# Four copies of loaded tiles in the edge stages, and a node pass that gathers from two tables instead of one

## The chip, the cores and the metric

The kernel runs on one core of one Trainium2 chip. The metric is the device time of one execution, in microseconds (us). The engines are named as in the profile: PE is the matrix engine (PEld its weight loads), DVE the vector engine, ACT the scalar engine, POOL the GpSimd engine, SP the sync engine, which here only issues transfers. ACT and POOL issue transfers too.

## The reference

Two graph layers on 50,000 nodes with 256 features and 12,500 edges that are sorted by destination:

```python
def sage(h, Wl, b, Wr):                       # layer 0, used twice
    agg = segment_sum(h[src], dst, n) * inv_deg[:, None]
    return agg @ Wl.T + b + h @ Wr.T
h = relu(sage(x, W1l, b1, W1r))               # 256 -> 512
x = layernorm(x + sage(h, W2l, b2, W2r))      # 512 -> 256
...
edge_emb = (relu(raw @ W_e1.T + b_e1) @ W_e2.T + b_e2) * (polarity + 0.01) @ W_le.T + b_le
aggr = segment_sum(relu(x[src] + edge_emb), dst, n)
h = (x + aggr) @ W_g1.T + b_g1
x = layernorm(x + relu(layernorm(h) * ln_g + ln_b) @ W_g2.T + b_g2)
```

## The kernel before

At most 12,500 nodes receive an edge, so sums over edges are kept in short tables with one row per edge (EPAD = 12,544) and one last row, number EPAD, for all nodes without an edge. `slot_tab` gives each node the row that is its own. Every float32 product is made of three products of rounded parts (`_hi`, `_lo`), in `product`, lines 143, 144 and 146; line 152 (`turned`) is the transpose on PE.

The program is a chain of stages with a barrier between them:

1. `setup` loads and splits the weights and fills the tables' last rows.
2. `edge0`, 49 batches of 256 edges: POOL gathers x[src] (L421) and scatters the slots (L425); PE transposes; DVE makes a running sum by destination (the scans, L497 and L507); PE multiplies by W1l; DVE scales and adds the bias (L525). ACT stores x[src] as it came in `xs_tab` (L471), and the result p1 twice: in `p1_tab` (L475) and in the first 512 columns of `pq_tab` (L476).
3. `edge1`, 49 batches: POOL gathers the slot of each source node (L598), then its row of `p1_tab` (L607). SP loads x[src] again (L584), PE transposes it (stage `turn_x`), transposes p1 (`turn_p`), adds the product with W1r (`h`). ACT applies the relu, DVE scans, and PE multiplies by W2l (`q`). The result q2 goes to columns 512 to 767 of `pq_tab`.
4. `dense1`, 98 groups of 512 nodes: POOL gathers one row of `pq_tab`, 768 columns, for each node (L787, four gathers of 128 rows in a group), adds the q2 part to x (`add_x`, L795) and computes the inverse root for the norm (`root`, L800, L802). PE makes h and z, ACT and DVE split the relu and do the layer norm. The x of the next layer goes to `x1_tab`.
5. `edge2`, 49 batches: the edge network, the message and the sum, into `agg_tab`.
6. `dense2`, 98 groups, the second node pass.

Each engine runs its own list of stages by `pipelined`, in a loop that is unrolled for 8 items. A pair (stage, lag) means that in step i the engine does that stage for item i - lag, in the order of the list; an engine does everything in that order and waits where a semaphore isn't there yet:

```python
    peeled(range(head))
    with eng.Fori(head // TURN, tail // TURN) as turn:
        for i in range(TURN):
            for stage, lag in stages:
                stage(turn + (i - lag) // TURN, (i - lag) % TURN)
```

`ring(n, ...)` makes n copies of a tile that items use in turn, `upto(k, u, back)` is the semaphore value at which item i - back is done, and `landed(k, u, before)` the value at which the transfer into this copy has landed, `before` uses ago. All loaded tiles of the stages edge0 to edge2 and of dense1 have two copies before. Tile names have a prefix by stage in the profile, without numbers: e_ for edge0, edge1 and edge2, d_ for dense1, f_ for dense2. `p_tab` in rows is `p1_tab`, `x_tab` is `x1_tab`.

The loop of POOL in dense1, whose order matters below:

```python
            def gather(k, u):
                pool.wait_ge(slot_in[u], landed(k, u))
                pool.wait_ge(h_ps, upto(k, u, 2, KH))
                pool.wait_ge(xb_ok, upto(k, u, 2))
                for j in range(J):
                    pool.sem_inc(waited, 1)
                    pool.indirect_dma_start(out=pq[u][:, j, :], ..., in_=pq_tab, ...)
...
            pipelined(pool, NG, [(add_x, 1), (root, 3), (gather, 0)])
```

## Time and profile before

| | |
|---|---|
| time, median of 3 runs (lowest to highest) | 3688.32 us (3687.47 to 3689.69) |
| the profiled execution's own time | 3669.97 us |
| its span | 3668.2 us |
| mean granted clock of PE | 0.953 of full speed |
| PE busy | 3163.0 us, 86% |
| DVE, ACT, POOL busy | 62%, 45%, 55% |
| moved by transfers | 599.56 MB, mean 163 GB/s |

The spans of the stages, read off the first and last instructions on their tiles: edge0 about 41 to 401 us, edge1 401 to 839, dense1 839 to 2411, edge2 2411 to 2656, dense2 2656 to 3668. A row of a profile view tells of a group of instructions how long they ran and how long their engine had been idle ahead of them, with the instruction that ended the idle time (`<-`). "issue" stands for idle time in which nothing that the profile shows was waited for.

### The profile page before, as it was taken

To read this page: it belongs to the slowest core of one execution; us is meant where nothing else is said; L and a number is where in the kernel's file an instruction comes from. 1 tells how busy PE (TensorE), PEld (TensorE's weight loads), DVE (VectorE), ACT (ScalarE), POOL (GpSimd) and SP (SyncE) were. 2 spreads that over 40 slices of the span, in tenths; PEclk is the share of its full clock that TensorE was granted. 3 is DMA by queue.
4 is the path that set the end of the run, shared out by engine and by line. 5 is a ranking of instruction groups with operands and counts; after the bars stand their busy time and mean duration, and the time that the engine had idled before them with its cause. 6 is when DMAs were issued, how large, how long until landed. Compare 5 with 4: busy or idle time off the path is not lost. (4 is left out here: it accounts for less than half of the span.)

```text
span 3668.2 us, 69799 instructions
## 1 busy us (share of the span) xinstructions
PE 3163.0 (86%) x22651; PEld 2919.2 (80%) x22651; DVE 2262.0 (62%) x5287; ACT 1654.2 (45%) x2794; POOL 2003.9 (55%) x1972
## 2 busy tenths in 40 slices
PE   3666588987998988999998999978779999999997
PEld 2445588887888887888888888867779999999997
DVE  4666467774555555555555555556557777777776
ACT  0000133332333333333333333334459888888887
POOL 3655455544444444445544554434367777777774
PEclk7888799998999999999999999989989999999999
DMA  5878545544555555555555545545565555555553
GB/s 140 241 238 248 164 139 147 147 124 157 168 169 169 164 160 165 173 170 164 170 164 168 173 158 165 161 126 165 153 139 162 163 156 162 156 163 163 155 162 107
DMA packets 293646, 599.56 MB, mean 163 GB/s; under 512 B 89162, under 2 KB 167376, under 8 KB 293456
## 3 DMA queue, kind: packets, MB, share of 16 engines
q0 software_dynamic: 73696, 257.08, 26.3%
q10 hardware_dynamic: 94864, 192.70, 14.3%
q1 hardware_dynamic: 124896, 147.06, 13.5%
q8 instruction: 141, 2.31, 0.2%
q14 instruction: 49, 0.40, 0.0%
HBM read 403.50 MB, written 193.18 MB: 163 GB/s over the span
## 5 line engine op out<-in xcount | busy, mean ns | idle before, releaser
L858 ACT ACTIVATE d_hT_hi<-d_psH 128x512 fp32r<-128x512 f32 x392 | 234.8, 599 | 907.8 <-PE d_psH L146 907.8
L795 POOL TENSOR_TENSOR d_xb<-d_pq,d_x 128x1024 f32<-128x1024 f32 x98 | 232.5, 2372 | 601.7 <-DMA d_pq<-pq_tab,d_slot 343.5
L787 POOL DMA_INDIRECT d_pq<-pq_tab,d_slot x392 | 398.8, 1017 | 203.1 <-issue 127.3
L1167 POOL DMA_INDIRECT f_ag<-agg_tab,f_slot x392 | 398.9, 1018 | 168.4 <-issue 154.0
L887 DVE SCALAR_TENSOR_TENSOR d_hT_lo<-d_psH,d_hT_hi 128x512 fp32r<-128x512 f32 x392 | 270.8, 691 | 349.1 <-ACT d_hT_hi L858 347.8
L143 PE MATMUL d_psZ<-w2r_hi,d_hT_hi 128*128 128x256 f32 x1568 | 386.8, 280 | 0.0
L144 PE MATMUL d_psZ<-w2r_lo,d_hT_hi 128*128 128x256 f32 x1568 | 386.7, 279 | 0.0
L152 PE MATMUL d_psH<-ident,d_pq 128*128 128x128 f32 x1568 | 249.6, 284 | 140.3 <-DMA d_pq<-pq_tab,d_slot 119.3
L143 PE MATMUL d_psH<-d_xT_hi,w1r_hi 128*128 128x512 f32 x784 | 355.9, 454 | 0.0
L152 PEld LDWEIGHTS d_psH<-ident,d_pq 128*128 128x128 f32 x1568 | 193.3, 145 | 186.9 <-issue 132.5
L144 PE MATMUL d_psH<-d_xT_lo,w1r_hi 128*128 128x512 f32 x784 | 319.3, 407 | 0.0
L898 DVE TENSOR_TENSOR d_zs<-d_psZ,d_xb 128x512 f32<-128x512 f32 x196 | 135.5, 691 | 297.0 <-PE d_psZ L146 295.4
L143 PEld LDWEIGHTS d_psZ<-w2r_hi,d_hT_hi 128*128 128x128 f32 x1568 | 294.4, 188 | 9.1
L144 PEld LDWEIGHTS d_psZ<-w2r_lo,d_hT_hi 128*128 128x128 f32 x1568 | 294.0, 188 | 8.6
L1296 DVE TENSOR_TENSOR f_os<-f_psO,f_x 128x512 f32<-128x512 f32 x196 | 133.8, 683 | 197.1 <-PE f_psO L146 186.9
L146 PE MATMUL d_psH<-d_xT_hi,w1r_lo 128*128 128x512 f32 x784 | 254.1, 406 | 0.0
L146 PE MATMUL d_psZ<-w2r_hi,d_hT_lo 128*128 128x256 f32 x1568 | 248.0, 279 | 0.0
L1257 ACT ACTIVATE f_o<-f_os,f_o_shift,f_o_rs 128x256 f32<-128x256 f32 x392 | 203.9, 592 | 87.2 <-POOL f_o_shift L1179 87.2
L1177 POOL TENSOR_TENSOR f_u_rs<-f_u_ve,minus_half 128x4 f32<-128x4 f32 x98 | 180.7, 1844 | 88.3 <-DVE f_u_ve L1320 88.3
L865 ACT ACTIVATE d_x<-d_zs,d_shift,d_rs 128x256 f32<-128x256 f32 x392 | 203.0, 591 | 20.3 <-POOL d_shift L802 20.2
L146 PEld LDWEIGHTS d_psZ<-w2r_hi,d_hT_lo 128*128 128x128 f32 x1568 | 212.0, 188 | 0.0
L144 PE MATMUL f_psO<-wg_lo,f_hT_hi 128*128 128x256 f32 x784 | 206.1, 284 | 0.0
(192 smaller groups left out, 9453.1 us busy)
## 6 DMA issues: line engine op xcount, KB each, us to landing
d_x<-in_x SPq DMA_DIRECT2D x98, 512.0 KB
x_tab<-d_x ACTq DMA_DIRECT2D x98, 512.0 KB, 6.0
f_x<-x_tab SPq DMA_DIRECT2D x98, 512.0 KB, 6.2
out_rows<-f_o ACTq DMA_DIRECT2D x98, 512.0 KB, 3.4
p_tab<-e_p ACTq DMA_DIRECT2D x49, 512.0 KB
pq_tab<-e_p ACTq DMA_DIRECT2D x49, 512.0 KB
e_line<-in_dst_line SPq DMA_DIRECT2D x144, 128.5 KB
xs_tab<-e_xs ACTq DMA_DIRECT2D x49, 256.0 KB, 3.5
```

Source lines behind the costliest of these rows:

```text
L143: pe.matmul(ps, left(0, k), right(0, k), start=(fresh and k == 0), stop=False, skip_group_check=skip)
L144: pe.matmul(ps, left(0, k), right(1, k), start=False, stop=False, skip_group_check=skip)
L146: final = pe.matmul(ps, left(1, k), right(0, k), start=False, stop=(k == n_k - 1), skip_group_check=skip)
L152: return pe.matmul(ps, tile, ident, start=fresh, stop=closed, is_transpose=True, skip_group_check=True)
L787: pool.indirect_dma_start(out=pq[u][:, j, :], out_offset=None, in_=pq_tab, in_offset=at(slot[u][:, j:j + 1]), bounds_check=bound, oob_is_e ...
L795: pool.tensor_tensor(xb[u][:], pq[u][:, :, HID:HID + D], x[u][:], ALU.add).then_inc(xb_ok, 1)
L858: act.activation(hT[0][u][:, m, :], psH[m % 2][:], ACT.Relu).then_inc(h_hi, 1)
L865: final = act.activation(x1[u][:, j, :], zs[u][:, j, :], ACT.Identity, bias=shift[u][:, j:j + 1], scale=rs[u][:, j:j + 1])
L887: dve.scalar_tensor_tensor(out=hT[1][u][:, m, :], in0=psH[m % 2][:], scalar=0.0, in1=fl(hT[0][u][:, m, :]), op0=ALU.max, op1=ALU.subtract) ...
L1167: pool.indirect_dma_start(out=ag[u][:, j, :], out_offset=None, in_=agg_tab, in_offset=at(slot[u][:, j:j + 1]), bounds_check=bound, oob_is_ ...
L1177: pool.tensor_tensor(rs[u][:], ve[u][:], minus_half[:], ALU.pow).then_inc(rooted[n], 1)
L1257: final = act.activation(result[u][:, j, :], total[u][:, j, :], ACT.Identity, bias=shift[u][:, j:j + 1], scale=rs[u][:, j:j + 1])
```

## The change

Tables: `xs_tab` (x[src], one row per edge) becomes `xT_tab`, stored transposed, 256 rows of 12,544 columns. `pq_tab` is gone: p1 is stored once, in `p1_tab`, and q2 in its own `q2_tab`.

edge0: four copies of the loaded tiles, of the sum and of the inverse degree. ACT copies the transposed x out of PSUM (`keep_xT`) and stores that; the scan reads the copy in SBUF instead of PSUM. One p1 store of the two is gone. The orders of PE and DVE are new.

edge1: SP loads the transposed x, so PE's `turn_x` is gone and ACT and DVE split the loaded tile itself. Four copies. POOL gathers p1 one item later than the slots. PE's lags fall from (q 8, turn_p 2, turn_x 1, h 2) to (turn_p 1, h 1, q 4).

dense1: four copies of x, slot and gathered rows; instead of four gathers of 768 columns a group has four of 512 columns (p1) and four of 256 (q2), before and behind `add_x`.

edge2: four copies; new lags. dense2 is unchanged.

```diff
 def edge0(...)
-            pipelined(pe, NB, [(p, 4), (turn_rank, 2), (turn_x, 1)])
+            pipelined(pe, NB, [(turn_x, 0), (turn_rank, 1), (p, 4)])
...
+            def keep_xT(k, u):
+                act.wait_ge(x_ps, upto(k, u))
+                act.wait_ge(s_ok, upto(k, u, 4, KD))
+                act.wait_ge(xT_out[u], landed(k, u, 1, ring=4))
+                act.activation(xT[u][:], ps_x[u][:].rearrange("p (c n) -> p c n", c=KD),
+                               ACT.Identity).then_inc(xT_ok, 1)
...
-                act.dma_start(by_part(item_rows(pq_tab[:, 0:HID], k, u, BATCH)), p1[u][:]).then_inc(p1_out[u], 16)
...
-            pipelined(act, NB, [(store_xs, 1), (store_p1, 5), (hi, 3)])
+            pipelined(act, NB, [(keep_xT, 1), (store_xT, 2), (hi, 3), (store_p1, 6)])
...
-            pipelined(dve, NB, [(rows, 5), (scan, 2), (ranks, 1), (lo, 3)])
+            pipelined(dve, NB, [(ranks, 1), (scan, 2), (inverse, 2), (lo, 3), (rows, 5)])
...
 def edge1(...)
-            pipelined(sp, NB, [(load_xs, 1), (load_idx, 0), (load_line, 2)])
+            pipelined(sp, NB, [(load_idx, 0), (load_x, 0), (load_line, 0)])
...
-            pipelined(pool, NB, [(gather_slot, 0), (gather_p1, 0)])
+            pipelined(pool, NB, [(gather_slot, 0), (gather_p1, 1)])
...
-            pipelined(pe, NB, [(q, 8), (turn_p, 2), (turn_x, 1), (h, 2)])
+            pipelined(pe, NB, [(turn_p, 1), (h, 1), (q, 4)])
...
-            pipelined(act, NB, [(store_q2, 9), (relu, 4), (x_hi_, 2), (s_hi_, 6)])
+            pipelined(act, NB, [(x_hi_, 0), (relu, 1), (s_hi_, 3), (store_q2, 6)])
...
-            pipelined(dve, NB, [(x_lo_, 0), (rows, 6), (s_lo_, 4), (keeps, 2), (scan, 2)])
+            pipelined(dve, NB, [(x_lo_, 0), (keeps, 1), (scan, 2), (s_lo_, 3), (rows, 5)])
...
 def dense1(...)
-        x = ring(2, "x", ROWS)
-        slot = ring(2, "slot", [P, J], I32)
-        pq = ring(2, "pq", [P, J, HID + D])
+        x = ring(4, "x", ROWS)
+        slot = ring(4, "slot", [P, J], I32)
+        pg = ring(4, "pg", [P, J, HID])
+        qg = ring(4, "qg", ROWS)
...
+            def gather_p1(k, u):
+                pool.wait_ge(slot_in[u], landed(k, u, ring=4))
+                pool.wait_ge(h_ps, upto(k, u, 4, KH))
...
+            def gather_q2(k, u):
+                pool.wait_ge(slot_in[u], landed(k, u, ring=4))
+                pool.wait_ge(xb_ok, upto(k, u, 4))
...
-            pipelined(pool, NG, [(add_x, 1), (root, 3), (gather, 0)])
+            pipelined(pool, NG, [(gather_p1, 0), (add_x, 2), (gather_q2, 0), (root, 4)])
...
 def edge2(...)
-            pipelined(pe, NB, [(mlp1, 0), (mlp2, 1), (turn_back, 2)])
+            pipelined(pe, NB, [(turn_back, 7), (mlp1, 0), (mlp2, 1)])
...
-            pipelined(act, NB, [(message, 3), (r_hi_, 1), (rp_hi_, 0), (agg_, 4), (store, 4)])
+            pipelined(act, NB, [(message, 4), (rp_hi_, 0), (store, 9), (r_hi_, 2), (agg_, 8)])
...
-            pipelined(dve, NB, [(scan, 4), (keeps, 2), (scaled, 0), (r_lo_, 2), (rp_lo_, 1)])
+            pipelined(dve, NB, [(rp_lo_, 4), (scaled, 0), (r_lo_, 5), (keeps, 6), (scan, 8)])
```

POOL's row of instructions in dense1, two groups of it in the middle of the stage, before. The number behind a tile's name is its copy; a gather counts as DMA, x4 are four in a row:

```order
L787 DMA d_pq0<-pq_tab,d_slot0 128x768 x4
L795 TENSOR_TENSOR d_xb0<-d_pq0,d_x0 128x1024
L800 TENSOR_TENSOR d_rs0<-d_ve0,minus_half 128x4
L802 TENSOR_TENSOR d_shift0<-d_shift0,d_rs0 128x4
L787 DMA d_pq1<-pq_tab,d_slot1 128x768 x4
L795 TENSOR_TENSOR d_xb1<-d_pq1,d_x1 128x1024
```

The same engine and place now:

```order
L799 DMA d_pg0<-p1_tab,d_slot0 128x512 x4
L816 TENSOR_TENSOR d_xb0<-d_qg2,d_x2 128x1024
L808 DMA d_qg0<-q2_tab,d_slot0 128x256 x4
L821 TENSOR_TENSOR d_rs0<-d_ve0,minus_half 128x4
L823 TENSOR_TENSOR d_shift0<-d_shift0,d_rs0 128x4
L799 DMA d_pg1<-p1_tab,d_slot1 128x512 x4
```

Before, `add_x` stands right behind the gather whose rows it adds; now it adds the rows of two items ago, and eight gathers stand in a group instead of four.

POOL's row in edge1, before, where a gather of p1 stands right behind the gather of the slots that it reads:

```order
L598 DMA e1_slot0<-slot_tab,e1_idx0 128x1 x2
L607 DMA e1_pg0<-p1_tab,e1_slot0 128x512 x2
L598 DMA e1_slot1<-slot_tab,e1_idx1 128x1 x2
L607 DMA e1_pg1<-p1_tab,e1_slot1 128x512 x2
L598 DMA e1_slot0<-slot_tab,e1_idx0 128x1 x2
```

And now:

```order
L616 DMA e1_slot2<-slot_tab,e1_idx2 128x1 x2
L625 DMA e1_pg1<-p1_tab,e1_slot1 128x512 x2
L616 DMA e1_slot3<-slot_tab,e1_idx3 128x1 x2
L625 DMA e1_pg2<-p1_tab,e1_slot2 128x512 x2
L616 DMA e1_slot0<-slot_tab,e1_idx0 128x1 x2
```

The gather of p1 has moved behind the slot gather of the next item; it reads slots that were asked for one step earlier.

## Rows read from the trace of the kernel before

**Rows 1.** Stages by window: busy us of each engine (instructions), granted clock, DMA share, GB/s
```profile
37.00:401.00 364.00, 231.34 (x882) 171.56 (x882) 223.06 (x445) 32.14 (x50) 205.45 (x196) 0.82 0.76 231
401.00:839.00 438.00, 368.24 (x2940) 358.61 (x2940) 286.50 (x491) 128.46 (x147) 216.58 (x196) 0.94 0.45 133
839.00:2411.00 1572.00, 1413.41 (x9408) 1272.34 (x9408) 845.01 (x1668) 530.55 (x883) 752.59 (x686) 0.97 0.51 165
2411.00:2656.00 245.00, 200.15 (x1568) 188.16 (x1568) 152.29 (x293) 109.70 (x245) 102.78 (x98) 0.97 0.56 158
2656.00:3668.00 1012.00, 944.98 (x7840) 925.08 (x7840) 736.98 (x2352) 853.36 (x1470) 724.49 (x784) 0.98 0.56 153
```

**Rows 2.** Tile views: ns of one, min/median/max, and first to last start in us
```profile
L421 POOL DMA_INDIRECT e_xs<-in_x,e_idx x98: 1004/1044/1484, 41.5 to 375.8; - x98
...
L607 POOL DMA_INDIRECT e_pg<-p_tab,e_slot x98: 993/1002/2037, 409.1 to 804.0; - x98
...
L795 POOL TENSOR_TENSOR d_xb<-d_pq,d_x x98: 2336/2373/2401, 852.1 to 2379.5; 128x1024 f32<-128x1024 f32 x98
...
L985 POOL DMA_INDIRECT e_xg<-x_tab,e_idx x98: 994/1000/1388, 2413.7 to 2644.1; - x98
```

**Rows 3.** Waits of PE in dense1: us in total, times, longest
```profile
PE d_psH L152 <- DMA d_pq<-pq_tab,d_slot: 119.3, 71, 5.5
...
PE d_psH L152 <- issue: 21.0, 8, 3.2
...
PE d_psT L152 <- DMA d_x<-in_x: 8.7, 1, 8.7
```

**Rows 4.** Groups in dense1, POOL: busy us, mean ns | idle before
```profile
L787 POOL DMA_INDIRECT d_pq<-pq_tab,d_slot x391 | 397.8, 1017 | 165.3 <-issue 127.3 <-PE d_psH L146 37.9
...
L800 POOL TENSOR_TENSOR d_rs<-d_ve,minus_half 128x4 f32<-128x4 f32 x98 | 102.3, 1044 | 31.9 <-DVE d_ve L912 31.6
```

**Rows 5.** Timeline of POOL in dense1: start us, us, [idle before]
```profile
1546.94 0.20 POOL L802 TENSOR_TENSOR d_shift<-d_shift,d_rs 128x4 f32<-128x4 f32 x1
1547.84 1.08 POOL L787 DMA_INDIRECT d_pq<-pq_tab,d_slot  x1 [0.71 <-issue]
1549.22 1.00 POOL L787 DMA_INDIRECT d_pq<-pq_tab,d_slot  x1 [0.30 <-issue]
```

**Rows 6.** Groups in edge0, POOL
```profile
L421 POOL DMA_INDIRECT e_xs<-in_x,e_idx x98 | 103.9, 1060 | 141.4 <-DMA e_idx<-idx_tab 88.5 <-PE e_ps_x L152 26.3 <-issue 26.2
L425 POOL DMA_INDIRECT slot_tab<-e_idx x98 | 101.6, 1036 | 29.9 <-issue 28.0 <-DMA e_idx<-idx_tab 1.2 <-DMA xs_tab<-e_xs 0.6
```

**Rows 7.** DMA view of edge0, ACT's queue: packets, MB, share of 16 engines
```profile
q10 hardware_dynamic: 39896, 64.09, 50.7%
```

**Rows 8.** Timeline of edge1, PE's weight loads
```profile
605.70 0.19 PEld L143 LDWEIGHTS e_ps_h<-e_xT_hi,w1r_hi 128*128 128x128 f32 x1
...
608.53 0.19 PEld L143 LDWEIGHTS e_ps_q<-w2l_hi,e_sT_hi 128*128 128x128 f32 x1
...
612.60 0.86 PEld L152 LDWEIGHTS e_ps_h<-ident,e_pg 128*128 128x128 f32 x8 [1.18 <-issue]
...
613.43 0.47 PEld L152 LDWEIGHTS e_ps_x<-ident,e_xs 128*128 128x128 f32 x4
```

**Rows 9.** Timeline of edge1, DVE and POOL
```profile
605.45 1.23 DVE L710 TENSOR_TENSOR e_sT_lo<-e_sT,e_sT_hi 128x1024 fp32r<-128x1024 f32 x1 [0.16 <-ACT e_sT_hi L671]
...
605.56 1.99 POOL L607 DMA_INDIRECT e_pg<-p_tab,e_slot  x1 [2.24 <-PE e_ps_h L152]
...
607.14 2.75 DVE L704 TENSOR_TENSOR_SCAN e_sT<-e_keep,e_sT,e_hT 128x256 f32<-128x256 f32 x4
...
607.86 1.00 POOL L607 DMA_INDIRECT e_pg<-p_tab,e_slot  x1 [0.30 <-issue]
```

**Rows 10.** Timeline of edge2, PE's weight loads at the start of two batches
```profile
2499.89 0.19 PEld L143 LDWEIGHTS e_ps_r<-e_rp_hi,we_hi 65*128 65x128 f32 x1 [0.84 <-ACT e_rp_hi L1036]
...
2504.68 0.19 PEld L143 LDWEIGHTS e_ps_r<-e_rp_hi,we_hi 65*128 65x128 f32 x1 [1.02 <-ACT e_rp_hi L1036]
```

More of the change, by code:

```diff
@@ L361, in _, with edge0 @@
             mm.then_inc(folded, 1)
[L364 removed]
+def edge0(nc, A, W, B, ident, idx_tab, inv_deg, slot_tab, xT_tab, p1_tab):
     ctx = ExitStack()
@@ L383, in edge0 @@
         ps_p = [ps("ps_p0", T * HID), ps("ps_p1", T * HID)] * (TURN // 2)
-        idx_in, line_in, xs_in = S.two("idx_in"), S.two("line_in"), S.two("xs_in")
-        slot_put, xs_out, p1_out = S.two("slot_put"), S.two("xs_out"), S.two("p1_out")
+        idx_in, line_in, xs_in = S.ring("idx_in", 4), S.ring("line_in", 4), S.ring("xs_in", 4)
+        slot_put, xT_out, p1_out = S.ring("slot_put", 4), S.ring("xT_out", 4), S.two("p1_out")
         ones_ok, waited, keep_ok, rank_ok, rank_ps = (sem(n) for n in (
             "ones_ok", "waited", "keep_ok", "rank_ok", "rank_ps"))
-        x_ps, s_ok, s_hi, s_lo, inv_ok, p_ps, p1_ok = (sem(n) for n in (
-            "x_ps", "s_ok", "s_hi", "s_lo", "inv_ok", "p_ps", "p1_ok"))
+        x_ps, xT_ok, s_ok, s_hi, s_lo, inv_ok, p_ps, p1_ok = (sem(n) for n in (
+            "x_ps", "xT_ok", "s_ok", "s_hi", "s_lo", "inv_ok", "p_ps", "p1_ok"))
         block = ctx.enter_context(nc.Block())
@@ L500, in scan @@
             def scan(k, u):
-                dve.wait_ge(x_ps, upto(k, u))
-                dve.wait_ge(s_hi, upto(k, u, 2))
-                dve.wait_ge(s_lo, upto(k, u, 2))
+                dve.wait_ge(keep_ok, upto(k, u))
+                dve.wait_ge(xT_ok, upto(k, u))
+                dve.wait_ge(s_hi, upto(k, u, 4))
+                dve.wait_ge(s_lo, upto(k, u, 4))
                 dve.wait_ge(s_ok, upto(k, u, 1, KD))
@@ L609, in gather_p1 @@
                                             bounds_check=slot_bound, oob_is_err=False).then_inc(pg_in[u], 16)
[L611 removed]
+            pipelined(pool, NB, [(gather_slot, 0), (gather_p1, 1)])
         @block.tensor
         def _(pe):
[L615 to L622 removed]
             def turn_p(k, u):
[L625 removed]
+                pe.wait_ge(pg_in[u], landed(k, u, 0, T, ring=4))
                 pe.wait_ge(h_ok, upto(k, u, 2))
@@ L746, in dense1 @@
         psZ = [ps("psZ0", J * D), ps("psZ1", J * D)] * (TURN // 2)
-        x_in, slot_in, pq_in, x1_out = S.two("x_in"), S.two("slot_in"), S.two("pq_in"), S.two("x1_out")
+        x_in, slot_in, pg_in, qg_in = (S.ring(n, 4) for n in ("x_in", "slot_in", "pg_in", "qg_in"))
+        x1_out = S.two("x1_out")
         waited, xT_ps, xT_hi, xT_lo, h_ps, h_hi, h_lo = (sem(n) for n in (
@@ L940, in edge2 @@
         ps_a = [ps("ps_a0"), ps("ps_a1")] * (TURN // 2)
-        idx_in, line_in, raw_in, xg_in, agg_out = (S.two(n) for n in (
-            "idx_in", "line_in", "raw_in", "xg_in", "agg_out"))
+        idx_in, line_in, raw_in, xg_in = (S.ring(n, 4) for n in ("idx_in", "line_in", "raw_in", "xg_in"))
+        agg_out = S.two("agg_out")
         waited, line_ok, keep_ok, rp_ok, rp_hi, rp_lo, r_ps, r_hi, r_lo = (sem(n) for n in (
```

243 lines of the change are left out of this document (120 added, 123 removed).

## The prediction

> **What bounds the kernel now.** The page gives PE 86% of the span, so I first cut the span into its stages and read each by itself [rows 1]. The reader should see how different they are. Dense2, which the change leaves alone, keeps PE busy 945 of 1012 us. In dense1 it is 1413 of 1572, in edge2 200 of 245, in edge1 368 of 438, in edge0 231 of 364, and there the granted clock is 0.82 and DMA 0.76. So no single engine fills the edge stages; they are chains of waits. The tile views give each stage's period from the first and last start of an instruction [rows 2]. Two gathers stand in an edge batch, so 1.3 us is taken off ahead of dividing by 48 intervals: edge0 (375.8 - 41.5 - 1.3) / 48 = 6.94 us, edge1 (804.0 - 409.1 - 1.3) / 48 = 8.20, edge2 (2644.1 - 2413.7 - 1.3) / 48 = 4.77. Dense1 is (2379.5 - 852.1) / 97 = 15.75 us a group. Then the waits: in dense1 PE waits 119.3 + 21.0 + 8.7 = 149 us in all, 1.52 us a group, nearly all for the gathered rows [rows 3]. What PE needs there is thus 15.75 - 1.52 = 14.2 us at the clock of that stage.
>
> The question for each stage is the same: with the latencies covered by four copies, which engine's own work is then the longest?
>
> **Dense1.** The change removes nothing from PE, DVE or ACT. It takes away the wait for landing, since rows are now asked for up to four groups ahead. But it doubles the gathers, and a gather's price on POOL does not fall with its row: 1.00 to 1.04 us is the median for rows of 1 KB and of 2 KB [rows 2], and 1.017 the mean for rows of 3 KB [rows 4]. Between two gathers in a row lie 0.30 us, and the first gather behind a computation starts after 0.71 us [rows 5]. From the group's whole idle time I take the mean of that first gap: 165.3 us less the three gaps of 0.30 in each of 98 sets of four (88.2) leave 77 us for 98 first gathers, 0.79 each [rows 4]. In the new order each set of four stands behind a computation. POOL's group is then
>
> - eight gathers, 8 x 1.017 = 8.14
> - six gaps of 0.30 and two of 0.79 = 3.38
> - add_x 2.37 [rows 2]
> - root 1.04 + 0.20 [rows 4, 5], and small gaps, 0.2
>
> together 15.3 us. That is more than PE's 14.2, and 0.45 less than the 15.75 of now. POOL becomes the bound of dense1, and of PE's 1.52 us only 0.45 come back: 0.45 x 97 = 44 us. I checked whether POOL would also wait: add_x of item i - 2 wants the sum of item i - 4, which follows add_x two steps before; root wants the variance of i - 4; gather_p1 wants h of i - 4. All are two or more steps old if POOL is the slowest. Bounds: if both first gaps were 0.30, 14.4 (gain 131); if POOL lost a further 0.9 us a group to waits, 16.2 (loss 44). I take 15.3, since every term has a row.
>
> **Edge0.** Removed: the wait for indices (88.5 us) and for PE (26.3) ahead of the gathers [rows 6], since an index tile is free four batches later. POOL then does four transfers a batch, (103.9 + 101.6) / 49 = 4.19 us, and the "issue" gaps (26.2 + 28.0) / 49 = 1.11, so 5.30. I add 0.15 for gathers that meet a subtraction of DVE more often (below): 5.45. DVE has 223.06 / 49 = 4.55 us a batch and fits under it, as does PE (4.7 at a clock of 0.82) [rows 1]. DMA: 0.76 x 364 / 49 = 5.65 us of all 16 engines a batch now. ACT's queue is 50.7% of 359 us, 3.71 us a batch, for 1,280 KB [rows 7]; without the second store of p1, 768 KB, it is about 2.2, so 4.15 in all, a share of 0.76 as now. Hidden, then, but if it were not, 5.65 is the upper end from this side. ACT's new copy, 0.6 us a batch, lies in an engine that is busy 32 of 364 us [rows 1]. Gain (6.94 - 5.45) x 48 = 71 us; ends 5.3 (79) and 6.2 (36), the second if one more wait per batch remains.
>
> **Edge1.** PE's own work in a batch is h, 608.53 - 605.70 = 2.83; q, 612.60 - 1.18 - 608.53 = 2.89; turn_p, 613.43 - 612.60 = 0.83 [rows 8]; turn_x (0.45) goes. Sum 6.55 at full clock; the clock in this stage and in dense2 is 0.94 to 0.98 [rows 1], so 6.7, and 0.1 for small waits: 6.8. POOL no longer waits for slots between two gathers; its four transfers are 216.58 / 49 = 4.42 and four gaps of 0.3, 5.6. DVE has 286.50 / 49 = 5.85 [rows 1]. PE is the bound. I followed the loop of h, relu, s_hi, s_lo and q through the new lags: s_lo of item i - 3 ends about 7.3 us after the start of PE's step i, and q of it begins at 10.4, so 3 us are left. Gain (8.20 - 6.8) x 48 = 67, and 4 more for a shorter drain (q trails by 4 items instead of 8): 71; ends 7.4 (38) and 6.6 (81).
>
> **Edge2.** From one batch's start to the next are 4.79 us with 1.02 idle, so 3.77 of work [rows 10]. DVE has 152.29 / 49 = 3.1, ACT 2.2 and its issues, POOL 2.6 [rows 1]. I take 3.95 with a clock near 0.98 and some waits for stores: (4.77 - 3.95) x 48 = 39, less 5 for a longer fill (rp_lo of item 0 now stands behind the loads of items 0 to 3 on DVE and SP): 34; ends 3.8 (42) and 4.4 (13).
>
> **A lock between DVE and POOL.** One gather took 1.99 us instead of 1.00: it began while DVE subtracted two SBUF tiles. Another, wholly inside four scans that also read two SBUF tiles, took 1.00 [rows 9]. So a subtraction costs POOL up to 1 us when they meet, and a scan nothing. This matters since edge0's scan now reads SBUF instead of PSUM, as does edge1's x_lo. For x_lo the end is 0.7 us a batch on POOL in edge1, 6.3, still under PE. The Trainium skill, "SBUF — State Buffer", section "SBUF: two separate sides", says that a DVE operation with two SBUF inputs and a GpSimd operation that reads SBUF take a port pair that they share exclusively, for the whole instruction. By that rule the two scans would lock POOL out in every batch of edge0, and the row of the subtraction agrees with it while the row inside the scans does not; the sum goes by the rows.
>
> **Sum.** 44 + 71 + 71 + 34 = 220 us off the profiled execution of 3669.97 us, so 3450. The median of the runs shown is 18 us above that execution; the difference is taken from the median: 3688 - 220 = 3468 us.
>
> **Rivals.**
> 1. The edge stages give half. They are chains; if a wait that I have not found takes each period half-way back, 88 of 176 us are lost and the time is 3556. For it speaks that DVE (5.85) and PE (6.7) lie close in edge1; against it, that each has four copies. 0.17.
> 2. POOL in dense1 waits as well. At 16.2 us a group dense1 loses 44 instead of gaining: 3468 + 88 = 3556. For it: POOL becomes the longest list and has waits of three kinds in it. 0.12.
> 3. PE stays the bound in dense1. The gathers cost less than their rows say, 14.3 us a group or less, 97 us more: 3371. Against it: no gather in four stages has a median under 1.00. 0.07.
> 4. The scans of edge0 do lock POOL: two of about 0.73 us each give 5.45 + 1.46 = 6.9, and edge0 keeps its time: 3539. 0.06.
> 5. Slower than before: the gathers in dense1 get dearer because up to four groups of them are outstanding, so that POOL has to wait for room. 176 us come from the edge stages, so dense1 has to lose more than that, 1.8 us a group: 17.6, or each of the eight gathers 0.28 us dearer than in the sum. At 0.4 dearer, 18.5 us, the time is 3688 - 176 + 267 = 3779. For it: the wait for landing grew to 5.5 us [rows 3]; against it: DMA's share is 0.51 [rows 1]. 0.04.
> 6. The change is hidden altogether: only if dense1 loses just what the edges gain. 0.02.
>
> **How the numbers follow.** The forecast has 0.52. It and its own ends (every stage's ends can't come together; half of them, up or down) give 3420 to 3530. Rivals 1, 2 and 4 lie at 3539 to 3556 with 0.35 together, and 3 at 3371. The range reaches from 3400 to 3570 and leaves out about 0.06 of rival 3, 0.06 of rivals 5 and 6, and the tails. A difference of 0.2% (7.4 us) can be told from no change here. Faster 0.93, same 0.02, slower 0.05.
>
> **What would show it.** In dense1: the period of add_x 15.3 us, POOL busy 11.8 us a group with no wait longer than a gap, PE now waiting for gathered rows or for DVE behind add_x about 1 us a group. In edge0 no wait for e_idx and a period near 5.45; in edge1 PE idle under 0.2 us a batch, no transposes of x; in edge2 the waits for e_rp_hi gone. The forecast is wrong where the gathers' price changes with their size or number, or where an edge stage shows a new wait of over 0.5 us a batch.

## The result, and the profile after

The changed kernel takes 3573.12 us, the median of four runs (3567.70 to 3580.36); the kernel before took 3689.01 us on the same chip (3687.47 to 3699.57). The ratio is 0.9681, with a 95% interval of 0.9656 to 0.9707. So the change made the kernel faster by 116 us; I had forecast 220 us, and the time lies 3 us above the upper end of my range. One run of a later kernel, the one with both gains, took 5279.80 us at a granted clock of 0.669 and is left out of every figure below; all other runs agree with those of the same kernel within 1.1%.

The profiled execution has a span of 3565.7 us, 102.5 less than that of before. Cut into the same stages as [rows 1]:

```profile
36.00:340.00 304.00, 201.93 (x882) 154.91 (x882) 226.75 (x443) 61.22 (x99) 220.12 (x196) 0.87 0.72 192
340.00:689.00 349.00, 323.06 (x2744) 322.22 (x2744) 279.45 (x491) 122.43 (x147) 252.47 (x196) 0.97 0.59 167
689.00:2257.00 1568.00, 1410.05 (x9408) 1274.10 (x9408) 810.07 (x1666) 507.83 (x882) 1147.56 (x1078) 0.96 0.63 165
2257.00:2552.00 295.00, 228.21 (x1568) 220.44 (x1568) 146.36 (x295) 104.49 (x245) 119.03 (x98) 0.83 0.46 132
```

The tile views that answer to [rows 2]:

```profile
L428 POOL DMA_INDIRECT e_xs<-in_x,e_idx x98: 1007/1045/1470, 39.5 to 315.1; - x98
...
L625 POOL DMA_INDIRECT e_pg<-p_tab,e_slot x98: 994/1001/1909, 350.8 to 655.9; - x98
...
L816 POOL TENSOR_TENSOR d_xb<-d_qg,d_x x98: 2333/2392/2412, 718.4 to 2228.4; 128x1024 f32<-128x1024 f32 x98
...
L1006 POOL DMA_INDIRECT e_xg<-x_tab,e_idx x98: 992/998/2790, 2260.4 to 2530.7; - x98
```

With periods worked out as in the prediction (first to last start, less 1.3 us for a second gather, by 48; dense1 by 97):

| stage | period before | forecast | after | stage's length before, after | gain forecast | gain |
|---|---|---|---|---|---|---|
| edge0 | 6.94 | 5.45 | 5.71 | 364, 304 | 71 | 60 |
| edge1 | 8.20 | 6.8 | 6.33 (PE's 6.45) | 438, 349 | 71 | 89 |
| dense1 | 15.75 | 15.3 | 15.57 | 1572, 1568 | 44 | 4 |
| edge2 | 4.77 | 3.95 | 5.60 | 245, 295 | 34 | -50 |

Dense2 is as before (1013 us against 1012). The gains add to 103 us, the difference of the spans. Of the 117 us that are missing from my sum, 84 lie in edge2, which became slower than it had been, 40 in dense1 and 11 in edge0; edge1 gave 18 more. A stage's length also holds its start and its end, and these cost what the periods don't show. By its period dense1 gained (15.75 - 15.57) x 97 = 17 us; but its first `add_x`, now two items behind the gathers, starts 28 us after the stage's first instruction instead of 12. In edge2 the period accounts for 40 of the 50 us; the rest is its end, 23 us from the last gather on instead of 13.

**Edge2.** The waits of the stage (total us, times, longest):

```profile
DVE e_rp L1094 <- DMA e_pol<-pol_tab: 132.4, 48, 4.2
POOL e_xg L1006 <- PE e_ps_e L151: 102.1, 34, 6.7
...
PE e_ps_e L148 <- DVE e_r_lo L1103: 47.8, 27, 3.2
```

DVE waits in 48 of 49 batches for the polarity, which SP loads. A tile that has four copies should have been there long before. The timeline of DVE and SP over one batch (start, duration, what it is, idle time before it) shows why it is not:

```profile
2402.86 0.41 DVE L1110 TENSOR_TENSOR e_keep<-e_line 128x256 f32<-128x256 int32 x1
...
2403.49 0.36 SPq L986 DMA_DIRECT2D e_line<-in_dst_line  x1
...
2404.06 0.36 SPq L975 DMA_DIRECT2D e_idx<-idx_tab  x1
...
2404.60 0.33 SPq L991 DMA_DIRECT2D e_raw<-in_edge_t  x1
2405.03 0.34 SPq L992 DMA_DIRECT2D e_pol<-pol_tab  x1
2407.21 0.42 DVE L1094 TENSOR_TENSOR e_rp<-e_raw,e_pol 65x256 f32<-65x256 f32 x1 [2.32 <-DMA e_pol<-pol_tab]
2407.55 0.68 DVE L1103 SCALAR_TENSOR_TENSOR e_r_lo<-e_ps_r,e_r_hi 128x512 fp32r<-128x512 f32 x1
```

SP's list is `load_idx` 0, `load_raw` 0, `load_line` 2. The line of item i - 2 may be loaded when `keeps` of item i - 6 is done, and DVE does exactly that one in its own step i. So SP issues the raw and the polarity of item i + 1 only behind DVE's `keeps` of step i, they land 2.2 us after the issue, and DVE stands idle for them in every batch. The four copies of the line are spent on the lags: 2 on SP and 6 on DVE leave none over, and the wait for the line holds every load that stands behind it in SP's list. With PE waiting for DVE's `r_lo`, its granted clock in this stage is 0.83, against 0.97 before [rows 1].

**Dense1.** POOL's timeline over one group, which answers to [rows 5]:

```profile
1501.10 0.20 POOL L823 TENSOR_TENSOR d_shift<-d_shift,d_rs 128x4 f32<-128x4 f32 x1
1501.93 1.08 POOL L799 DMA_INDIRECT d_pg<-p_tab,d_slot  x1 [0.63 <-issue]
1503.31 1.00 POOL L799 DMA_INDIRECT d_pg<-p_tab,d_slot  x1 [0.30 <-issue]
...
1507.54 2.39 POOL L816 TENSOR_TENSOR d_xb<-d_qg,d_x 128x1024 f32<-128x1024 f32 x1 [0.63 <-DVE d_zs L919]
1510.09 1.01 POOL L808 DMA_INDIRECT d_qg<-q_tab,d_slot  x1 [0.15 <-POOL d_xb L816]
...
1516.16 0.20 POOL L823 TENSOR_TENSOR d_shift<-d_shift,d_rs 128x4 f32<-128x4 f32 x1
```

A steady group takes 1516.16 - 1501.10 = 15.06 us, and 0.63 of that is a wait ahead of `add_x`, though `add_x` wants the sum of a group that lies two further back. Once in eight groups the same wait is 4.5 to 7.1 us long, a while after PE had stood still at the place where the unrolled loop of eight items begins anew. The median step of `add_x` is 15.06 us, and the nine steps at such places are 18.9 to 21.5. The timeline of one of them:

```profile
1442.74 0.67 PE L157 MATMUL d_psH<-ident,d_pg 128*128 128x128 f32 x4 [3.20 <-issue]
...
1446.83 0.59 PE L148 MATMUL d_psH<-d_xT_hi,w1r_hi 128*128 128x512 f32 x1 [2.56 <-issue]
...
1462.33 2.40 POOL L816 TENSOR_TENSOR d_xb<-d_qg,d_x 128x1024 f32<-128x1024 f32 x1 [6.29 <-DVE d_zs L919]
```

Two rows of dense1's waits: the second is that of `add_x`, the first is a longer one that stands behind it:

```profile
ACT d_x L886 <- POOL d_shift L823: 507.1, 90, 21.5
...
POOL d_xb L816 <- DVE d_zs L919: 114.7, 80, 10.0
```

ACT waits in 90 groups, 5.6 us each, for POOL's `root` ahead of its norm. This wait closes a ring that I had not followed. ACT does `norm` of item i - 3 in its step i, but POOL does `root` of i - 3 last in its step i + 1. Behind `norm` in ACT's list stands `x_hi` of item i, from which come DVE's `x_lo`, PE's h and z, DVE's sum, and for that sum POOL's `add_x` waits. So PE runs on POOL's heels, and what PE loses at its loop's end can't be caught up. So far this is a reading of the lists and the waits; the norm at lag 4, below, tests it.

**Edge0.** The groups that answer to [rows 6] (busy us, mean ns, idle before):

```profile
L434 POOL DMA_INDIRECT slot_tab<-e_idx x98 | 110.5, 1127 | 29.9 <-issue 27.4 <-PE e_ps_x L157 1.5 <-DMA e_idx<-idx_tab 0.9
L428 POOL DMA_INDIRECT e_xs<-in_x,e_idx x98 | 109.7, 1119 | 66.4 <-DMA e_idx<-idx_tab 37.9 <-issue 27.5 <-PE e_ps_x L157 0.6
```

The waits for indices and for PE are gone but for one at the start (36.7 of the 37.9 us). But a transfer takes 1.12 us on POOL in the mean, where it took 1.05.

### The profile page after: what moved, and what is told of

Read it like the earlier page. It is cut to its first block and busy times, and to the rows that moved or that the text cites. A ratio compares the mean times of both kernels' runs of the same rounds, so it can differ in the third digit from the quotient of the medians.

```text
span 3565.7 us, 70243 instructions
## 1 busy us (share of the span) xinstructions
PE 3112.6 (87%) x22455; PEld 2899.2 (81%) x22455; DVE 2219.3 (62%) x5287; ACT 1648.6 (46%) x2843; POOL 2466.4 (69%) x2364
## 5 line engine op out<-in xcount | busy, mean ns | idle before, releaser
L799 POOL DMA_INDIRECT d_pg<-p_tab,d_slot x392 | 398.3, 1016 | 199.5 <-issue 159.7
L879 ACT ACTIVATE d_hT_hi<-d_psH 128x512 fp32r<-128x512 f32 x392 | 222.7, 590 | 525.8 <-PE d_psH L151 525.8
L808 POOL DMA_INDIRECT d_qg<-q_tab,d_slot x392 | 393.0, 1002 | 104.7 <-issue 92.6
L901 DVE TENSOR_TENSOR d_xT_lo<-d_psT,d_xT_hi 128x1024 fp32r<-128x1024 f32 x98 | 119.9, 1224 | 448.1 <-ACT d_xT_hi L871 448.1
L157 PE MATMUL d_psH<-ident,d_pg 128*128 128x128 f32 x1568 | 245.9, 281 | 118.1 <-DVE d_hT_lo L908 88.9
L908 DVE SCALAR_TENSOR_TENSOR d_hT_lo<-d_psH,d_hT_hi 128x512 fp32r<-128x512 f32 x392 | 260.2, 683 | 114.0 <-ACT d_hT_hi L879 111.7
L157 PEld LDWEIGHTS d_psH<-ident,d_pg 128*128 128x128 f32 x1568 | 190.3, 144 | 163.1 <-DVE d_hT_lo L908 73.2
L816 POOL TENSOR_TENSOR d_xb<-d_qg,d_x 128x1024 f32<-128x1024 f32 x98 | 234.1, 2388 | 115.8 <-DVE d_zs L919 114.7
```

The source lines that it names most:

```text
L157: return pe.matmul(ps, tile, ident, start=fresh, stop=closed, is_transpose=True, skip_group_check=True)
L799: pool.indirect_dma_start(out=pg[u][:, j, :], out_offset=None, in_=p1_tab, in_offset=at(slot[u][:, j:j + 1]), bounds_check=bound, oob_is_e ...
L808: pool.indirect_dma_start(out=qg[u][:, j, :], out_offset=None, in_=q2_tab, in_offset=at(slot[u][:, j:j + 1]), bounds_check=bound, oob_is_e ...
L816: pool.tensor_tensor(xb[u][:], qg[u][:], x[u][:], ALU.add).then_inc(xb_ok, 1)
L879: act.activation(hT[0][u][:, m, :], psH[m % 2][:], ACT.Relu).then_inc(h_hi, 1)
L908: dve.scalar_tensor_tensor(out=hT[1][u][:, m, :], in0=psH[m % 2][:], scalar=0.0, in1=fl(hT[0][u][:, m, :]), op0=ALU.max, op1=ALU.subtract) ...
```

## Experiments

Each kernel is compared with the kernel before on its own chip. The medians of the kernel before were 3673.41, 3663.66 and 3676.69 us for the three sets of four kernels. The ratios given are not quite those of the medians. The runs of one kernel differ by 0.1 to 0.3%, and so I read an edit's worth in a stage from the stage's period.

### Edge2: which wait is the bound?

Theory A: the new lags make SP's loads wait for DVE. Rival B: whatever the loads do, another ring of the stage (PE, ACT, DVE) holds it, as it did before.

```diff
-            pipelined(sp, NB, [(load_idx, 0), (load_raw, 0), (load_line, 2)])
+            pipelined(sp, NB, [(load_idx, 0), (load_raw, 0), (load_line, 4)])
```

> The changed kernel, with one number changed in edge2: SP loads the destination line of item i - 4 in its step i instead of item i - 2. Theory A: edge2 is slower than before because of a loop through SP. SP's load of line i - 2 waits for the comparison of item i - 6, which DVE does in its own step i; the loads of raw and pol for item i + 1 stand behind that wait, and DVE's step i + 1 starts with them, so their landing of over 2 us is in every batch. With lag 4 the wait is two DVE steps old: period of the gathers from 5.6 to about 4.0 us, the stage from 295 to about 215 us, total 3573 - 80 = 3493. Theory B: edge2 is slow for another reason (more outstanding transfers, the half clock of PE): the stage stays over 280 us, total over 3560.

Measured: 3533.50 us, ratio 0.9619 (0.9593 to 0.9646). Edge2's period fell from 5.60 to 4.71 us, where I had expected 4.0. So the wait for the line did cost 0.89 us a batch, and it was not the whole. The waits of the stage now:

```profile
DVE e_rp L1094 <- DMA e_pol<-pol_tab: 91.3, 45, 5.4
POOL e_xg L1006 <- PE e_ps_e L151: 61.5, 28, 5.8
```

DVE still waits for the polarity. Either the lags hold it by a second ring, or something that is no matter of order does. The next kernel puts all orders of this stage back, and keeps the four copies:

```diff
-            pipelined(sp, NB, [(load_idx, 0), (load_raw, 0), (load_line, 2)])
+            pipelined(sp, NB, [(load_raw, 0), (load_line, 1), (load_idx, 1)])
-            pipelined(pe, NB, [(turn_back, 7), (mlp1, 0), (mlp2, 1)])
+            pipelined(pe, NB, [(mlp1, 0), (mlp2, 1), (turn_back, 2)])
-            pipelined(act, NB, [(message, 4), (rp_hi_, 0), (store, 9), (r_hi_, 2), (agg_, 8)])
+            pipelined(act, NB, [(message, 3), (r_hi_, 1), (rp_hi_, 0), (agg_, 4), (store, 4)])
-            pipelined(dve, NB, [(rp_lo_, 4), (scaled, 0), (r_lo_, 5), (keeps, 6), (scan, 8)])
+            pipelined(dve, NB, [(scan, 4), (keeps, 2), (scaled, 0), (r_lo_, 2), (rp_lo_, 1)])
```

> The changed kernel with the lists and lags of all engines of edge2 as they were before, but with four copies of the tiles. Theory A (the copies alone bring little, the chain of stages sets the period): edge2 takes 235 to 250 us as before, total 3573 - 50 = 3523. Theory B (the two copies were what held edge2 before): period under 4.3 us, stage under 220 us, total under 3500.

Measured: 3482.29 us, ratio 0.9478 (0.9452 to 0.9504). The period is 3.73 us on POOL and 3.83 on PE, while the kernel before had 4.77 with the same orders and two copies. So the copies alone bring what I had forecast for this stage and a little more; the new orders took it away and 0.8 us beyond.

The second ring, as I then read it from the trace of the kernel with the line at lag 4: raw lands; behind `scaled` DVE does `r_lo` of five items ago; PE's `mlp2` waits for that; POOL's gather, one item short of the raw's, waits for `mlp2`; SP's `load_idx` waits for that gather to land; and the raw that stands behind `load_idx` is the one three items on. Three steps in about 14.1 us, 4.71 each. If that is so, it is enough to put the raw ahead of the indices in SP's list, with the indices one item later:

```diff
-            pipelined(sp, NB, [(load_idx, 0), (load_raw, 0), (load_line, 2)])
+            pipelined(sp, NB, [(load_raw, 0), (load_idx, 1), (load_line, 4)])
```

> The changed kernel, only SP's list in edge2 is (load_raw 0), (load_idx 1), (load_line 4) instead of (load_idx 0), (load_raw 0), (load_line 2). Theory A (with load_line at lag 4 the stage is held by a ring of three steps: raw lands, DVE's r_lo behind it, PE's mlp2, POOL's gather, its landing, SP's load_idx, and behind that the next raw; 3 x 4.71 = 14.1 us): with raw ahead of load_idx the ring has four steps and 14.1 / 4 = 3.5 us, so PE's 3.8 decides, total about 3482. Theory B (the wait is the landing of raw itself, or DVE's order, whatever SP does): period stays at 4.7, total 3533.

Measured: 3476.59 us, ratio 0.9499 (0.9473 to 0.9526), period 3.64 us on POOL and 3.74 on PE. Its tile view and its waits:

```profile
L1006 POOL DMA_INDIRECT e_xg<-x_tab,e_idx x98: 994/1000/2138, 2267.9 to 2443.8; - x98
```
```profile
POOL e_xg L1006 <- PE e_ps_e L151: 36.6, 32, 1.3
...
DVE e_rp L1094 <- DMA e_pol<-pol_tab: 19.1, 13, 4.6
```

DVE's wait for the polarity has fallen from 132.4 to 19.1 us in the whole stage, and comes 13 times instead of 48. Theory A stands, with two rings, both through SP's list. The new lags of the other engines are no worse than the old ones (the stage takes 209 us with them and 211 with the old, from dense1's last instruction to dense2's first); all of the loss was in the orders and lags of SP's three loads. PE's granted clock in the stage was 0.95, against 0.83 in the changed kernel: the low clock went with the waits.

### Dense1: POOL's own list, or the ring through ACT's norm?

```diff
-            pipelined(act, NG, [(relu((0, 1)), 1), (norm, 3), (x_hi, 0), (store_x1, 3), (relu((2, 3)), 1)])
+            pipelined(act, NG, [(relu((0, 1)), 1), (norm, 4), (x_hi, 0), (store_x1, 4), (relu((2, 3)), 1)])
```

> The changed kernel, with the layer norm and its store on ACT in dense1 one item later (lag 4 instead of 3), as late as POOL's root. Theory A: ACT waits in each group for POOL's root of item i - 3 ahead of its split of x, so PE can't run ahead of POOL, and the stall of PE at each loop end (some 5.7 us once in 8 groups) is handed on to POOL, which is the bound. With lag 4 PE is a step ahead and POOL's list runs without the long waits: period of add_x 15.6 to about 15.1, total 3573 - 45 = 3528. Theory B: the stall reaches POOL by another way (two copies of xb, h and z): no change, 3573 within 10.

Measured: 3481.45 us, ratio 0.9473 (0.9447 to 0.9499), period 14.64 us, where I had expected 15.1. That is 0.93 us a group less, 90 us in the stage, for one number in two places of a list; the whole kernel gained 76 us of it by the ratios. ACT's wait for POOL, in the stretch from 900 to 2000 us, fell from 352.1 to 49.7 us:

```profile
ACT d_x L886 <- POOL d_shift L823: 49.7, 13, 5.8
```

On POOL the gap ahead of `add_x` is gone:

```profile
1501.27 1.00 POOL L799 DMA_INDIRECT d_pg<-p_tab,d_slot  x1 [0.30 <-issue]
1502.29 2.42 POOL L816 TENSOR_TENSOR d_xb<-d_qg,d_x 128x1024 f32<-128x1024 f32 x1
1504.87 1.01 POOL L808 DMA_INDIRECT d_qg<-q_tab,d_slot  x1 [0.16 <-issue]
```

So POOL's own list is no longer than 14.6 us, and my 15.3 was too much.

The rival was that eight gathers instead of four are what dense1 suffers from. One table as before, with four copies:

```diff
-            pipelined(pool, NG, [(gather_p1, 0), (add_x, 2), (gather_q2, 0), (root, 4)])
+            pipelined(pool, NG, [(add_x, 2), (root, 3), (gather, 0)])
...
+                act.dma_start(by_part(item_rows(pq_tab[:, 0:HID], k, u, BATCH)), p1[u][:]).then_inc(p1_out[u], 16)
```

> The changed kernel with one table of 768 columns and four gathers in dense1's group, as before, but four copies; p1 is stored twice in edge0 again, and POOL's list is add_x 2, root 3, gather 0. Theory A (dense1 is bound by POOL's eight gathers now): POOL's group falls to about 9.7 us, PE is the bound, period of add_x about 14.5 instead of 15.6, so -105 us in dense1; edge0 gets the second p1 store back, 0 to +30: total 3470 to 3500. Theory B (PE's stall at the loop end and its chain are the bound in any case): period over 15.2, total over 3535.

Measured: 3547.58 us, ratio 0.9664 (0.9636 to 0.9692), period 15.44 us. I had expected 14.5 us if the gathers were the bound. Half of them are gone, and 0.13 us came of it. POOL now stands idle ahead of the root, 5.5 us in the median; the row shown is one just behind PE's loop end, where it is longest:

```profile
1451.86 1.04 POOL L814 TENSOR_TENSOR d_rs<-d_ve,minus_half 128x4 f32<-128x4 f32 x1 [12.48 <-DVE d_ve L926]
1452.98 0.20 POOL L816 TENSOR_TENSOR d_shift<-d_shift,d_rs 128x4 f32<-128x4 f32 x1
1453.89 1.08 POOL L801 DMA_INDIRECT d_pq<-pq_tab,d_slot  x1 [0.71 <-issue]
```

Here I had made a wait of my own: with `root` at lag 3 ahead of the gather, the gather of new rows stands behind a variance that DVE has only just made, and PE then waits for the rows. So this run says only that the gathers' number was not the bound of the changed kernel as it stood. Edge0's period was 5.69 us with the second store of p1, as against 5.71 without it: in the steady stage that store is hidden. The stage's end is not wholly so: edge1's first gather of p1 came at 362.5 us, and at 352.2 to 356.8 in the three kernels of the same set with one store.

The fair test takes the norm's wait away first. The first kernel puts the two gains together: the norm at lag 4, and edge2's orders of before, as shown above. The second also goes back to one table, with p1 stored twice and POOL's list in an order in which nothing is fresh. Only the new lines for dense1 are shown:

```diff
+            pipelined(act, NG, [(relu((0, 1)), 1), (norm, 4), (x_hi, 0), (store_x1, 4), (relu((2, 3)), 1)])
...
+            pipelined(pool, NG, [(gather, 0), (add_x, 2), (root, 4)])
```

> The changed kernel with the two separate gains together: in edge2 the orders and lags of before on all five engines (four copies kept), and in dense1 ACT's norm and store_x1 at lag 4. If the two causes lie in different stages and don't meet, the differences add: the first alone took 3482 and the second 3481 where the changed kernel's ratio would give 3556, so 74 and 75 us, and this gives 3407 (ratio 0.927). If the one had only moved idle time that the other also uses, it gives more than 3430.

> As the kernel with both gains, but p1 and q2 again side by side in one table of 768 columns, four gathers a group instead of eight, p1 stored twice; POOL's list in dense1 is the gather, add_x of two groups ago, root of four groups ago, and ACT's norm has lag 4, so nothing in POOL's list waits for something fresh. POOL's own work is then 4 x 1.017 + 3 x 0.30 + 0.79 + 2.37 + 1.24 = 9.4 us a group. Theory A (the eight gathers are what is left once ACT's norm is late enough): the period falls from 14.6 to PE's 14.2 or below, 40 to 60 us less than the kernel with both gains. Theory B (the loop of PE, DVE and ACT holds dense1, the gathers are hidden): the period stays at 14.6 within 0.1, the same time. Edge0 should stay at 5.7, since the second store of p1 was hidden in the earlier run.

Measured: with both gains 3388.49 us (three runs), ratio 0.9261 (0.9228 to 0.9293), dense1 at 14.60 us; with one table besides 3383.50 us, ratio 0.9242 (0.9216 to 0.9268), dense1 at 14.60 us too. The gains add: I had expected 0.927. And four gathers fewer are worth nothing that can be measured, even now. The groups of POOL between 900 and 2000 us with eight gathers, which answer to [rows 4]:

```profile
L799 POOL DMA_INDIRECT d_pg<-p_tab,d_slot x300 | 305.2, 1017 | 128.0 <-issue 114.6 <-PE d_psH L151 12.6 <-DVE d_zs L919 0.9
L808 POOL DMA_INDIRECT d_qg<-q_tab,d_slot x301 | 301.9, 1003 | 80.9 <-issue 80.7
L816 POOL TENSOR_TENSOR d_xb<-d_qg,d_x 128x1024 f32<-128x1024 f32 x75 | 180.2, 2402 | 3.3 <-DVE d_zs L919 1.5
```

POOL has work or its fixed gaps nearly all the time: it is full, and a steady group is about 14.45 us. With four gathers it is not, and there the steady group is PE's, which has no idle time between two ends of its loop. Two neighbouring groups in the middle of a pass:

```profile
1438.21 2.40 POOL L809 TENSOR_TENSOR d_xb<-d_pq,d_x 128x1024 f32<-128x1024 f32 x1 [4.18 <-DVE d_zs L912]
...
1452.15 2.40 POOL L809 TENSOR_TENSOR d_xb<-d_pq,d_x 128x1024 f32<-128x1024 f32 x1 [4.34 <-DVE d_zs L912]
```

1452.15 - 1438.21 = 13.94 us, which is also the median of all 97 steps. (The 14.04 in the expectation of the last kernel is the step just behind a loop's end.) That both kernels have a mean of 14.60 is by two different routes. With four gathers it is PE's 13.94 and nine steps at the ends of its loop, of 21.4 to 23.1 us. With eight it is nearly all POOL's: 14.45, a step of 15.8 in every eleventh group, where the gap ahead of one gather is 1.64 us instead of 0.30, and 14.9 at the end of POOL's own loop; a single step, of 19.4 us, has more of PE's loop end in it. So theory B had the number, 14.6, but not the reason, since the eight gathers are not hidden; theory A had the right bound for eight gathers, but left out what PE's loop ends cost with four.

### The loop's end

```diff
-TURN = 8
+TURN = 16
```

> The changed kernel, with TURN 16 instead of 8: the loops of all engines in all stages are unrolled for 16 items instead of 8, so that an engine comes to its loop's end half as often. Theory A (in dense1 the 5 to 7 us that POOL's add_x waits once in eight groups come from the loop's end, where PE stands still for 3 to 6 us, and cost 0.52 us of the 15.57 us of a group): period 15.3 us, dense1 25 us shorter, and in dense2 PE's idle time of the kind issue about half. Theory B (the stall has to do with items, such as late rows, not with the loop's end): period 15.57, or the stall comes at other places as often.

Measured: 3544.30 us, ratio 0.9635 (0.9599 to 0.9670), dense1's period 15.13 us instead of 15.57: 42 us of the stage, more than the 25 that half of the stalls would be. There are 3 loop ends instead of 9, since the part ahead of the loop grew as well, and PE has no idle time of the kind "issue" left in the stage. So the long waits of `add_x` did come from the loop's end. In dense2 I was wrong: it took 1019 us instead of 1007, from the first to the last instruction on its tiles, and PE's idle time of that kind rose there from 5 to 19 us. The number that is right for one stage is not for another; a TURN for each stage was not tried.

### Edge0: do the scans hold up POOL?

```diff
             def turn_x(k, u):
+                pe.wait_ge(s_ok, upto(k, u, 2, KD))
...
-                                           data1=xT[u][:, c, :], initial=start,
+                                           data1=ps_x[u][:, c * BATCH:(c + 1) * BATCH], initial=start,
```

> The changed kernel, only edge0's scan of x[src] reads PSUM, as before the change, instead of ACT's copy in SBUF; PE's turn_x then also waits until the scan of two batches ago is done. Theory A (the scans with two SBUF operands hold up POOL's gathers by about 0.26 us a batch): mean gather 1.05 to 1.07 us instead of 1.12, period 5.71 to 5.45 us, 12 us less in total (ratio to the kernel before 0.965 instead of 0.968). Theory B (gathers are long because of load on the transfers, or of the subtraction alone): mean gather stays at 1.12, no difference.

Measured: 3563.68 us, ratio 0.9729 (0.9702 to 0.9756). The period fell to 5.49 us and the mean of a transfer on POOL to 1.07 us, as theory A had it, but the total did not fall with them: the ratio is above the changed kernel's, which was taken on another chip. So I ran a pair on one chip, with the other mendings in both, where the second differs only by this edit:

> The changed kernel with ACT's norm and store_x1 at lag 4 in dense1, and in edge2 its own new orders, with SP's list (load_raw 0), (load_idx 1), (load_line 4). If the two add, dense1's period is 14.6 us and edge2's 3.64, against 3.79 in the kernel with both gains and the old orders in edge2: 7 us less than that kernel, ratio 0.924. It is also the partner of the next kernel.

> As the kernel before it in this row, only edge0's scan reads PSUM instead of ACT's copy in SBUF (PE's turn_x waits for the scan of two batches ago). The earlier run of this edit alone had edge0's period at 5.49 instead of 5.71 us, but its total was not lower than the changed kernel's. Theory A (the scan with two SBUF operands costs edge0 0.2 us a batch): edge0 has 5.5 instead of 5.7 and the total is 10 us lower, ratio 0.003 below its partner's. Theory B (something behind edge0 gives it back): the period falls and the total stays within 3 us.

Measured: 3387.79 us, ratio 0.9209 (0.9183 to 0.9236), and 3384.51 us, ratio 0.9196 (0.9169 to 0.9222). The first has dense1 at 14.63 and edge2 at 3.69 us, so the gains add here too. Edge0's period: 5.77 and 5.49 us. Edge1 began 11 us earlier (342.8 us instead of 354.1), and at the end of the span 5.6 us were left of it, the rest having gone in edge1 and dense1, whose periods (PE's in edge1) read 0.05 us longer. The medians differ by 3.3 us. Theory A holds for edge0; whether the total gains the 11 us or less stays open, at the size of the measurement's scatter.

What is plain is the mechanism. Two pairs of rows of the changed kernel, in edge0 and in edge1:

```profile
81.11 1.37 DVE L523 TENSOR_TENSOR_SCAN e_sT<-e_keep,e_sT,e_xT 128x256 f32<-128x256 f32 x2
81.26 1.40 POOL L434 DMA_INDIRECT slot_tab<-e_idx  x1 [0.30 <-issue]
...
499.73 2.67 DVE L712 TENSOR_TENSOR_SCAN e_sT<-e_keep,e_sT,e_hT 128x256 f32<-128x256 f32 x4
500.65 1.26 POOL L625 DMA_INDIRECT e_pg<-p_tab,e_slot  x1 [0.30 <-issue]
```

And the same place of edge0 where the scan reads PSUM:

```profile
87.28 1.36 DVE L524 TENSOR_TENSOR_SCAN e_sT<-e_keep,e_sT,e_ps_x 128x256 f32<-128x256 f32 x2
87.43 1.02 POOL L434 DMA_INDIRECT slot_tab<-e_idx  x1 [0.30 <-issue]
```

Counted over the timelines from 60 to 310 us: of the 38 gathers and scatters of the changed kernel's edge0 that lay beside these two scans (and at most the small operations for the inverse degree), 20 took over 1.15 us; of 22 with nothing of DVE's beside them, none; in the kernel whose scan reads PSUM, of 32 beside the scans, none. A third scan, that of the ranks, reads two SBUF tiles in both kernels; in the second, 7 of the 22 gathers that lay across it and the scans behind it took over 1.15 us.

Whether a gather is delayed depends on when it starts. In edge1 of the kernel before (450 to 750 us), those beside the scans alone took 1.00 us when they began up to 0.06 us after the start of a scan, 1.30 to 1.44 us at 0.12 to 0.23 us, 1.12 to 1.19 us at 0.36 to 0.40 us, and 0.99 to 1.07 us from 0.46 us on.

### All together

> Every edit that was found worth something, in one kernel: norm lag 4, SP's list of edge2, the scan from PSUM in edge0, TURN 16, and one table of 768 columns with four gathers a group (POOL's list: gather, add_x of two groups ago, root of four groups ago). With eight gathers POOL's own 14.45 us would hold dense1; with four it is PE, whose steady period was 14.04 us and whose loop ends cost 0.56 us a group. If the loop ends cost half, dense1 has 14.3 us a group, 30 us less than 14.6, and dense2 some 10 to 25 less: ratio about 0.91. If loop ends are no matter, 14.6 and a ratio of 0.921.

Measured: 3352.29 us, ratio 0.9108 (0.9073 to 0.9142), the fastest of all: 324 us less than the kernel before, where the change as made had brought 116. Dense1 has 14.06 us a group, since with four gathers PE alone decides and has few loop ends left: three steps of 19.1 to 20.6 us, all others near 13.94. Its window from 700 to 2090 us:

```profile
700.00:2090.00 1390.00, 1360.61 (x9316) 1248.28 (x9315) 821.24 (x1638) 516.99 (x862) 748.39 (x679) 0.99 0.59 185
```

PE is busy 98% of it at a clock of 0.99. With TURN 16 the one table is worth something at last: 13.94 us of PE's against the 14.45 of a full POOL. I didn't run it with two tables, so the shares of the two edits in the step from 14.69 (the kernel before it in this list) to 14.06 are worked out, not shown.

Not every part of it is a gain. Dense2 took 1021 us instead of 1005, the cost of TURN 16 there. And edge0's period is 5.84 us, not 5.49, for a wait of DVE for the stores of p1 that is 2 to 6 us in all in kernels with one store (30 to 340 us):

```profile
DVE e_p L548 <- DMA pq_tab<-e_p: 50.5, 32, 5.5
```

The share of DMA between 100 and 300 us is 1.00 there, against 0.78 in the kernel with one store and the same scan. So the second store was hidden under a period of 5.7 us, and is not under 5.5. No run has this store and this scan with TURN 8; TURN 16 alone left edge0 at 5.74.

## Why the prediction was wrong

**The method held, one stage failed it.** Cutting the span into stages, and asking which engine's list is the longest once the latencies are covered, gave the periods of edge0 and edge1 to within half a microsecond and the right direction for the whole. The sum was 117 us too good, and two steps made nearly all of it.

**Edge2, the step that failed.** I took "3.77 of work" from [rows 10] and added 0.18. That is right for what four copies can do: 3.83 with the old orders, 3.74 with SP's list mended. But the step assumed that four copies cover the latencies, and I never laid the lags beside the number of copies. For the line, 6 (DVE) less 2 (SP) is 4: nothing is left. Behind it stood the second ring, through the load of the indices, which held the stage at 4.71 us when the first was gone. I had even noted "a longer fill", that is, I looked at the new lags for what they do at the stage's start and not for what they do in its middle. Edge2 gave -50 instead of +34, with a new wait of 2.7 us a batch (132.4 / 49), where the prediction had named 0.5 as the sign of being wrong. The mechanism that I had bounded at 4.4 us was at 5.60, and the bound was no bound, as it was made of waits that the old trace shows.

**Dense1: a number that came near by two errors.** Forecast 15.3, measured 15.57. But POOL's own list is 14.45: the terms of the sum that were wrong are the first gaps, which I took as 0.79 each. Behind `shift` the gap is 0.63, and behind `add_x` 0.16 us; the mean of 0.79 over idle time in [rows 4] had waits and loop ends in it. That is 0.8 us a group of the 15.3. My lower bound of 14.4 had been near the right value, though for gaps of 0.30 that are not there. Against it stands the sentence "I checked whether POOL would also wait", which was wrong: I checked each wait of POOL for the age of what it wants, by lags, but not how ACT comes to it. A chain of lags has to be followed through every engine whose list it passes. The norm's lag of 3 against root's lag of 4 cost 0.93 us a group (shown by the norm at lag 4), part of it every group and part only at the loop's end. That the two errors nearly cancel, 0.85 too much work and 1.1 of waits, is luck. A third term I had put at nothing without a reason: `add_x` one item later makes the stage's start 16 us longer. With the 26 us of the period (15.57 - 15.3, 97 times) it makes about the 40 that dense1 lacks.

**Rival 2** (POOL waits as well, 16.2 us) thus had the right mechanism and too high a price. **Rival 3** (PE the bound at 14.3 or less, since gathers cost less than their rows say) did not come: a gather cost just what the rows said, 1.003 to 1.017 us, and POOL's list, at 14.45, stays above 14.3. PE became the bound only where four gathers were taken away again. **Rival 1** (a wait in the edge stages that I had not found) had the right form and near the right total, 3556; but the wait was in one stage and more than undid its gain, while the other two gained what they should.

**Edge0 and rival 4.** Forecast 5.45, measured 5.71; 5.49 once the scan reads PSUM again. The step that failed is the sentence that a scan costs nothing. It rested on one gather [rows 9]. Counted, 11 of the 39 gathers that lay beside the four scans alone in edge1 of the kernel before (450 to 750 us) took 1.30 to 1.44 us; I had picked one that began just as a scan did (0.72 us into a row of scans of 0.69 us each). In the changed kernel (400 to 600 us) all 31 that began about 0.26 us after a scan's start took 1.26 to 1.28 us, and the four that began 0.55 us after it took 1.00. The Trainium skill, "SBUF — State Buffer", section "SBUF: two separate sides", has a DVE operation with two SBUF inputs and a GpSimd operation that reads SBUF contend for a port pair, and whichever starts first holds it for its whole instruction. The runs agree in that the delay comes with two SBUF operands and goes with a PSUM operand, and in that a gather that begins with the scan (up to 0.06 us after it) is not delayed. They show also why rival 4's price, 0.73 us for each scan, was too high: a gather lost up to 0.44 us, once, less than the 0.69 us that one scan lasts. The rule was right for the scans, and I had set one row against it. Measured, the scans from SBUF cost 0.22 to 0.28 us a batch.

**Edge1.** Better than forecast: 6.45 us on PE, and PE is not idle at all between 400 and 640 us. The 6.55 us of work at full clock was slightly too much and the allowance of 0.1 for waits not needed. DVE's subtractions and scans made POOL's gathers 1.29 us long in the mean (252.47 / 196) instead of 1.10, and that stayed under PE's period, as the prediction had it.

**The second store of p1.** That it is hidden in edge0, as the prediction said, was shown for the changed kernel (5.69 against 5.71 us). It holds only at that period: with the scan from PSUM and both stores edge0 had 5.84 us instead of 5.49.
